# A written bank table, two output projections in step 0 and routing weights spread by DMA, in a scan and expert-attention kernel

### Which function is being tuned?

```python
# layer 1, x: [16, 512, 256]; 16 states per column
xp = x @ W_x.T                                   # 64 columns of dt, 16 of B, 16 of C
dt = softplus(xp[..., :64] @ W_dt.T + b_dt)
h = exp(dt * -exp(A_log)) * h + dt * B * x       # a scan over the 512 rows, per state
y = sum over the states of h * C + x * D_param
# layer 2: 16 experts with heads of 64 columns
rw = gating(x)                                   # [rows, 16] routing weights
q, k, v = sum over e of rw[:, e] * (x @ proj[e]) # one head, mixed from 16 experts
attn = softmax(causal(q @ k.T / 8)) @ v          # [rows, 64]
out = sum over e of (attn * rw[:, e]) @ o_proj[e]
```

### What was edited?

The ring is replaced by a written table, `STEP_USES`, that names the bank of each use. The experts are placed anew: 13, 14 and 15 go into steps 1, 2 and 3 of the next iteration in place of 14 in step 0 and 15 in step 3. The statistics of the input of the prepare stage move from step 0 to step 13 of the iteration before, and the load of that input moves with them. Two output projections stand in step 0. The routing weights are turned by TensorE (4 transposes), written to DRAM and read back spread over the partitions by four DMAs a sequence (2 MB in all); the product is then formed by GpSimd with the columns on the partitions, and the 32 transposes and 8 PSUM copies per sequence fall away. The product of the attention with `v` is formed turned (4 wide matmuls for 10 narrow ones). The negation in the softmax is folded into `q`. The gating is split over steps 4 and 5, the rounding of the normed rows moves, and the semaphore counts that stood ahead of some waits (`stand`) are dropped.

```diff
-EXPERTS_AT = {7: [0, 1], 8: [2], 9: [3], 10: [4], 11: [5, 6], 12: [7], 13: [8, 9], 14: [10, 11], 15: [12, 13]}
-LATE_AT = {0: [14], 3: [15]}
+EXPERTS_AT = {6: [0], 7: [1], 8: [2], 9: [3], 10: [4], 11: [5], 12: [6, 7], 13: [8], 14: [9, 10], 15: [11, 12]}
+LATE_AT = {1: [13], 2: [14], 3: [15]}
-TURN_AT = {0: 0, 1: 1, 3: 2, 5: 3}
-OUT_AT = {1: 0, 2: 1, 4: 2, 6: 3}
+MIX_AT = {1: 2, 2: 3}
+OUT_AT = {0: [0, 1], 4: [2], 5: [3]}
-ALL_USES = bank_uses()
+STEP_USES = [
+    ("output", "op0:2 op1:0"), ("stat", "stat:1"),
+    ("attend", "e13.0:3 e13.1:2"),
...
+ALL_USES = [(use.split(":")[0], stage, int(use.split(":")[1])) for stage, uses in STEP_USES for use in uses.split()]
@@ sync
+                if "attend" in on:
+                    wait_read(e, i, "rw")
...
+                    e.dma_start(rw_rows, rwT[:]).then_inc(rw_stored, 16)
+                    wait(e, rw_stored, (i - 1) * 16)
+                    for k in range(2):
+                        wait_filled(e, i, "pv" if k else "pt23")
+                        for odd in range(2):
+                            rows = rw_rows.rearrange("(j h) t -> h j t", h=2)[odd][:, k * 2 * P:(k + 1) * 2 * P]
+                            e.dma_start(spread_rw[odd * HD:(odd + 1) * HD, k],
+                                        rows.partition_broadcast(HD)).then_inc(rw_spread[k], 16)
@@ gpsimd
-                g.tensor_tensor(mix[:, t % 2], at[:, t, :].unsqueeze(1).broadcast_to([P, NE, HD]),
-                                rwn[:, t, :].unsqueeze(2).broadcast_to([P, NE, HD]),
-                                ALU.mult).then_inc(mixed, 1)
+                g.tensor_tensor(mixT[:, t % 2], atT[:, t * P:(t + 1) * P].unsqueeze(1).broadcast_to([P, KO, P]),
+                                spread_rw[:, t // 2, :, t % 2 * P:(t % 2 + 1) * P], ALU.mult).then_inc(mixed, 1)
@@ scalar
-                        for k in range(2):
-                            what = f"mix{t}.{k}"
-                            empty(i, what, mixT[:, t % 2, 4 * k:4 * k + 4, :],
-                                  shared(what)[:].rearrange("p (c m) -> p c m", c=4))
@@ vector
+            def input_stats(b):
+                dve.wait_ge(x_loaded, (b + 1) * 16)
+                for t in range(T):
+                    ins = w.bn_stats(st[:, t, :], xt[:, t, :])
+                ins.then_inc(x_stats, 1)
...
-                                w.tensor_reduce(mx[:, t:t + 1], shared(f"s{t}")[:, 0:(t + 1) * P], AX_X,
-                                                ALU.max).then_inc(vec_att, 1)
-                                dve.wait_ge(vec_att, step(VEC_ATT, f"mx{t}", b))
-                                w.tensor_scalar(nb[:, t:t + 1], mx[:, t:t + 1], -(HD ** -0.5), None,
-                                                ALU.mult).then_inc(vec_att, 1)
+                                w.tensor_reduce(nb[:, t:t + 1], shared(f"s{t}")[:, 0:(t + 1) * P], AX_X,
+                                                ALU.min).then_inc(vec_att, 1)
...
+                    if n == 13 and -1 <= i < NB - 2:
+                        input_stats(i + 2)
@@ tensor
-            def turn_mix(i, t):
-                pe.wait_ge(mixed, (i - 3) * T + t + 1)
-                for k in range(2):
-                    what = f"mix{t}.{k}"
-                    claim(i, what)
-                    for c in range(4):
-                        e = 2 * (4 * k + c)
-                        ins = m.transpose(shared(what)[:, c * P:(c + 1) * P],
-                                          mix[:, t % 2, e:e + 2, :].rearrange("p e d -> p (e d)"), ident[:])
-                    ins.then_inc(filled(what), 1)
...
-                            for t in range(T):
-                                for j in range(t + 1):
-                                    ins = m.matmul(shared("pv")[:, t * HD:(t + 1) * HD], pt[:, j, t * P:(t + 1) * P],
-                                                   qkv[:, j, 2 * HD:3 * HD], start=j == 0, stop=j == t)
+                            for j in range(T):
+                                ins = m.matmul(shared("pv")[:, j * P:L],
+                                               vv[:, j].rearrange("p h d -> p (h d)"), pt[:, j, j * P:L], start=j == 0, stop=j == T - 1)
```

More of the change, by code:

```diff
@@ L55 @@
+MIX_AT = {1: 2, 2: 3}
+OUT_AT = {0: [0, 1], 4: [2], 5: [3]}
+RESIDUAL_AT = {1: [0, 1], 5: [2], 6: [3]}
 SPAN = {"prepare": (-1, NB), "project": (1, NB), "attend": (2, NB), "output": (3, NB), "stat": (-1, NB + 2)}
[L58 to L92, removed]
@@ L95 @@
-BANKS = 4
-ALL_USES = bank_uses()
+BANKS = 4
+STEP_USES = [
+    ("output", "op0:2 op1:0"), ("stat", "stat:1"),
+    ("attend", "e13.0:3 e13.1:2"),
+    ("attend", "e14.0:0 e14.1:1"), ("project", "xh.0:3 xh.1:2"),
+    ("attend", "e15.0:0 e15.1:1"),
+    ("project", "logit:3"), ("output", "op2:2"),
+    ("output", "op3:0"), ("attend", "q:1 k:2"),
+    ("project", "e0.0:1 e0.1:2"), ("attend", "s0:0 s1:3"),
+    ("prepare", "xn.0:0 xn.1:3"), ("project", "e1.0:1 e1.1:2"),
+    ("attend", "s2:0 s3:3"), ("project", "e2.0:1 e2.1:2"),
+    ("project", "e3.0:1 e3.1:2"), ("prepare", "dtl:0"),
+    ("project", "e4.0:1 e4.1:2"), ("prepare", "dtp.0:3 dtp.1:0 c:1"),
+    ("project", "e5.0:2 e5.1:1"), ("attend", "rw:3 pt1:0 pt0:2"),
+    ("project", "e6.0:1 e6.1:3"), ("attend", "pt23:0"), ("project", "e7.0:2 e7.1:1"),
+    ("attend", "pv:3"), ("project", "e8.0:2 e8.1:1"),
+    ("project", "e9.0:0 e9.1:2 e10.0:1 e10.1:3"),
+    ("project", "e11.0:0 e11.1:2 e12.0:1 e12.1:3"),
+]
@@ L225, in scan_attention_kernel @@
         x2a = sb("x2a", [P, T, D])
-        xhi = sb("xhi", [P, CH, L], F16)
-        xlo = sb("xlo", [P, CH, L], F16)
+        xhi = sb("xhi", [P, 2, CH, L], F16)
+        xlo = sb("xlo", [P, 2, CH, L], F16)
         top8 = sb("top8", [P, T, 8])
@@ L241, in scan_attention_kernel @@
         x2c = late[:, 2 * T * L + T * D:].rearrange("p (t c) -> p t c", t=T)
-        mix = late[:, 0:2 * NE * HD].rearrange("p (k e d) -> p k e d", k=2, e=NE)
+        spread_rw = late[:, 0:2 * T * L].rearrange("p (k j c) -> p k j c", k=2, j=KO)
+        rw_rows = nc.dram_tensor("rw_rows", (NE, L), F32, kind="Internal").ap()
         wraw = late[:, 0:CH * NE * QKV].rearrange("p (h c) -> p h c", h=CH)
@@ L253, in scan_attention_kernel @@
         rwn = sb("rwn", [P, T, NE])
-        at = sb("at", [P, T, HD])
+        rwT = sb("rwT", [NE, L])
+        atT = sb("atT", [P, L])
+        vv = sb("vv", [P, T, 2, HD])
         mixT = sb("mixT", [P, 2, KO, P])
@@ L287, in scan_attention_kernel @@
         rw_kept, rwn_done = sem("rw_kept"), sem("rwn_done")
+        rw_stored, rw_spread = sem("rw_stored"), [sem(f"rw_spread{k}") for k in range(2)]
+        v_twice = sem("v_twice")
         mixed = sem("mixed")
-        passed = sem("passed")
         mb_full = [sem(f"mb{k}_full") for k in range(BANKS)]
@@ L403, in one @@
                     spread(-1, 1)
[L404 to L408, removed]
                 if isinstance(i, int) and i == 0:
@@ L442, in one @@
                     wait_read(e, i, "dtl")
-                    stand(e)
                     for g in range(NS // BG):
                         wait(e, b_spread[g], (i + 1) * 16)
-                        stand(e)
                     e.dma_start(b_rows, dtl[RANK:RANK + NS, :]).then_inc(b_kept, 16)
                     wait(e, b_kept, (i + 2) * 16)
-                    for g in range(NS // BG if not isinstance(i, int) or i >= 0 else 1):
-                        spread(i, g)
+                    spread(i, 0)
+                    if i + 2 < NB:
+                        e.wait_ge(pool_prep, step(POOL_PREP, "yinit", i + 1))
+                        load_x(i + 2)
+                    for g in range(1, NS // BG - 1 if i >= 0 else 1):
+                        spread(i, g)
+                if "attend" in on:
+                    wait_read(e, i, "rw")
+                    for k in range(2):
+                        wait(e, rw_spread[k], (i - 2) * 32)
+                    e.dma_start(rw_rows, rwT[:]).then_inc(rw_stored, 16)
+                    wait(e, rw_stored, (i - 1) * 16)
+                    for k in range(2):
+                        wait_filled(e, i, "pv" if k else "pt23")
[3 more added lines that the diff above has]
+                                        rows.partition_broadcast(HD)).then_inc(rw_spread[k], 16)
+                if "prepare" in on and (not isinstance(i, int) or i >= 0):
+                    spread(i, NS // BG - 1)
             iterations(e, one)
@@ L467, in _ @@
                             pattern=[[-1, P]], channel_multiplier=1).then_inc(pool_const, 1)
-            g.affine_select(out=causal[:], in_=causal[:], compare_op=ALU.is_ge, fill=MASKED, base=0,
+            g.affine_select(out=causal[:], in_=causal[:], compare_op=ALU.is_ge, fill=-MASKED, base=0,
                             pattern=[[-1, P]], channel_multiplier=1).then_inc(pool_const, 1)
@@ L519, in one @@
                             add_c(i, n - 2)
-                    if "output" in on and n in (1, 2):
```

(117 more changed lines are left out.)

110 lines of the change are left out of this document (35 added, 75 removed).

### Where does the old version spend its time?

How to read it: one execution, slowest core, us unless ns; L and a number is a source line. 1 busy time by engine, 2 the same in 40 slices (tenths; PEclk the granted TensorE clock), 3 DMA queues, 4 the chain that set the end, 5 groups by cost and what they waited for, 6 DMA issues and landing times.

```text
span 1613.9 us, 31443 instructions
## 1 busy us (share of the span) xinstructions
PE 1361.8 (84%) x11380; PEld 1188.0 (74%) x11380; DVE 1289.8 (80%) x2871; ACT 941.3 (58%) x2014; POOL 1267.1 (79%) x638
## 2 busy tenths in 40 slices
PE   2345859898998989898998999898898989999997
PEld 1334848778787877878787787878787787878885
DVE  3867888889888888888888898988888888889530
ACT  2666556574757566574756657575756657474212
POOL 3998878897988887998888899788888799786011
PEclk9955979999999999999999999999999999999998
DMA  4231312131130213113130313113021311210101
GB/s 156 89 144 41 131 42 106 41 119 67 40 146 28 119 41 146 41 72 114 41 145 2 145 41 119 67 40 146 33 114 41 145 41 75 98 40 2 40 1 39
DMA packets 40794, 125.02 MB, mean 77 GB/s; under 512 B 6145, under 2 KB 23746, under 8 KB 32194
## 3 DMA queue, kind: packets, MB, share of 16 engines
q1 hardware_dynamic: 40642, 123.03, 20.2%
HBM read 80.03 MB, written 8.91 MB: 55 GB/s over the span
## 4 chain that ended last, share of the span: by engine, by line
PE 56%; DVE 18%; ACT 12%; issue 8%; POOL 4%; DMA 1%; SPq 0%; DVEq 0%; ACTq 0%; POOLq 0%
PE mb L1114 25%; PE mb L1146 12%; DVE h L875 8%; PE hT L1102 8%; ACT ytmp L601 4%; DVE acc L919 3%; PE mb L1123 3%; PE mb L1218 2%; POOL v L482 2%; POOL yside L494 2%; ACT mixT L616 2%; ACT abar L587 2%; PE mb L1252 1%; PE mb L1244 1%; PE mb L1156 1%
## 5 line engine op out<-in xcount | busy, mean ns | idle before, releaser
L875 DVE TENSOR_TENSOR_SCAN h<-abar,v 128x512 f32<-128x512 f32 x512 | 620.1, 1215 | 10.3 <-POOL v L482 10.3
L587 ACT ACTIVATE abar<-dt,negA 128x512 f32<-128x512 f32 x480 | 333.8, 696 | 400.6 <-DVE h L875 400.4
L1114 PE MATMUL mb<-whi,xhi 128*128 128x192 f16 x2048 | 517.4, 253 | 20.2 <-ACT acc L643 15.3
L494 POOL TENSOR_TENSOR yside<-yside,ytmp 128x768 f32<-128x768 f32 x224 | 410.4, 1832 | 155.7 <-ACT ytmp L601 155.3
L482 POOL TENSOR_TENSOR v<-u,bb 128x1024 f32<-128x1024 f32 x224 | 531.0, 2375 | 0.0
L1114 PE MATMUL mb<-wlo,xhi 128*128 128x192 f16 x2048 | 516.5, 252 | 0.0
L1114 PE MATMUL mb<-whi,xlo 128*128 128x192 f16 x2048 | 516.0, 252 | 0.0
L1102 PE MATMUL hT<-ident,h 128*128 128x128 f32 x2048 | 296.9, 291 | 148.4 <-ACT ytmp L601 97.1
L919 DVE SCALAR_TENSOR_TENSOR acc<-mb,rws,acc 128x192 f32<-128x192 f32 x896 | 315.5, 412 | 125.6 <-PE mb L1114 116.5
L1102 PEld LDWEIGHTS hT<-ident,h 128*128 128x128 f32 x2048 | 246.4, 150 | 187.2 <-DVE h L875 150.9
L601 ACT ACTIVATE ytmp<-hT,ccur 128x256 f32<-128x256 f32 x624 | 248.9, 465 | 49.5 <-PE hT L1102 27.8
(11 more groups left out here) (134 smaller groups left out, 1410.4 us busy)
## 6 DMA issues: line engine op xcount, KB each, us to landing
bb<-b_rows SPq DMA_DIRECT2D x64, 1024.0 KB, 6.0
xt<-x_dram SPq DMA_DIRECT2D x16, 512.0 KB, 5.2
dt<-dt_next SPq DMA_DIRECT2D x16, 512.0 KB, 2.9
u<-u_next SPq DMA_DIRECT2D x16, 512.0 KB, 4.1
late<-x2a SPq DMA_DIRECT2D x16, 512.0 KB, 2.9
late<-late SPq DMA_DIRECT2D x16, 512.0 KB, 4.1
out_dram<-outt SPq DMA_DIRECT2D x16, 512.0 KB, 3.0
late<-Wqkv_dram SPq DMA_DIRECT2D x1, 3072.0 KB, 11.2
```

The lines of the kernel that those rows point to most:

```text
L494: g.tensor_tensor(yside[:], y_next[:, 1:4, :] if n == 0 else yside[:], ytmp[:, n % 2], ALU.add).then_inc(added_c, 1)
L587: a.activation(abar[half][:], src[:, half, :], ACT.Exp, scale=negA[:, half, n:n + 1]).then_inc(abar_done, 1)
L875: w.tensor_tensor_scan(h[:, n % 2, half, :], abar[half][:], v[:, n % 4, half, :], 0.0, ALU.mult, ALU.add).then_inc(scan_done, 1)
L1114: ins = m.matmul(dst, s[:, c, t * P:(t + 1) * P], wt[:, c, e * QKV:(e + 1) * QKV], start=j == 0, stop=j == len(parts) - 1)
```

### How long did it take before?

| what | value |
|---|---|
| median of 3 runs | 1616.27 us (1615.85 to 1616.7) |
| profiled execution | 1615.82 us, span 1613.9 us |
| TensorE matmul busy | 1361.8 us, 84% of the span |
| VectorE busy | 1289.8 us, 80% |
| GpSimd busy | 1267.1 us, 79% |
| ScalarE busy | 941.3 us, 58% |
| chain that ended last | PE 56%, DVE 18%, ACT 12%, issue 8%, POOL 4%, DMA 1% |
| DMA, whole execution | 125.02 MB, mean 77 GB/s |

### What was expected?

Near balance, TensorE leading, with the chain through VectorE where an iteration begins; 2.5 us for transposes and 1.4 for first steps, 3.9 of 89 us in some 16 iterations: 1616 - 62 = 1554 us, range 1510 to 1600.

### What happened to the run time?

The kernel now needs 4.7% less time.

The changed kernel takes 1538.6 us (1536.31 to 1545.29, 4 runs) where the kernel before takes 1616.49 us: a ratio of 0.9525, 95% interval 0.9495 to 0.9556, 77 us faster.

A forecast was written before the change was run, and what follows sets the result against it.

The forecast's parts named there:

- TensorE's transposes: The mix's transposes leave TensorE: net some 4 us an iteration, of which 2.5 us counted on the path.
- the first steps: Four input statistics and four expert combines leave VectorE's step 0, two output projections occupy TensorE: 1.4 us an iteration.
- what TensorE lacks is lost mostly where an iteration begins: At iteration start VectorE, busy 22.89 of 24 us, holds the chain; TensorE is busy 80.1 of 89 us.
- The strongest way to the other side: Routing weights through dt's queue make GpSimd's products or next scan wait 6 us an iteration: near 1650 us; slower 0.11.

The follow-up runs named there:

- the mix part: Kernel before with only routing weights turned, written to DRAM, spread by DMA, product formed turned, 32 transposes and 8 PSUM copies a sequence gone: 1598.98 us, 0.9907.

### Why the time came out inside the range, by other terms than the sum

The kernel got faster, as forecast, and 1538.6 us lies inside 1510 to 1600 us, 15 us below the 1554 us named. The sum that led there was mostly wrong, and that it came so close is luck. It held 40 us for TensorE's transposes and 22 us for the first steps. Measured were 15 us for the transposes' part, 40 us for a change of order that the sum didn't hold, and 22 us for all the rest.

**The main cause is the order of step 11, which the sum didn't hold.** Projecting expert 5 ahead of the turns of the softmax, in banks that do not hold dt, gives 40 of the 77 us when it alone is done in the kernel before (1575.98 us, 0.9751). TensorE stood there 2.2 us an iteration until VectorE had read dt out of a bank; in the 8 us from the end of that wait its granted clock averaged 0.65 and 0.89, and VectorE, which adds up the experts before the next scan, stood 3.6 us in the step. With the order changed alone, an iteration falls from 92.2 to 88.8 us and the clock in the step is 1.00. Of the 3.4 us, half is idle time of TensorE that went and half the same work done at a higher clock; what the shorter wait, the clock or VectorE's earlier scan would each give alone wasn't separated.

The Trainium skill, TensorE: Matmul & The Clock Gate, section "A second HAM failure mode: psum-queue depth-cycling", tells of a bf16 kernel that cycles through PSUM banks, and whose short idle gaps between groups of matmuls swing the clock between half and full rate. This trace agrees in kind, with one gap of 2.2 us in place of many short ones: with the gap 0.65, without it 1.00 in the same step.

**The step that failed: that what TensorE lacks is lost mostly where an iteration begins.** It was read from one window in which VectorE was busy 22.89 of 24 us; but TensorE was busy 22.42 us of that window, so only 1.6 of its 8.9 idle us lay there. The first 17 us of an iteration, in the kernel before:

```profile
756.10:773.00 16.90, 12.79 (x77) 10.52 (x75) 15.25 (x42) 9.23 (x20) 13.81 (x8) 0.90 0.01 3
```

They hold 4.1 of the 8.9 idle us, so the start is the largest place but under half, and it wasn't where the gain lay: the 2.2 us in step 11 brought 40 us, everything besides them and the mix part 22. The chain had the wait of step 11 in it, but it wasn't counted.

**Counting 2.5 us an iteration for TensorE's transposes** was the mis-sized term. The 4 us net of work did go: 3.6 us by the trace. But with the mix part alone, an iteration got 0.4 us shorter, since TensorE's idle time rose from 8.9 to 12.1 us; the kernel gained 15 us, where 2.5 us in 16 iterations had been counted as 40, and about half of the gain came after the last sequence's scan had begun. With the order of step 11 changed too, the mix part took nothing off an iteration (88.8 us with and without it) and 12.4 us off the end. Turned round, 32 idle transposes a sequence put into the changed kernel cost 20 us, and only 0.4 us an iteration while scans run. The most loaded engine, 90% busy, wasn't the limit.

**1.4 us an iteration for the first steps**, 22 us in 16 iterations, fits what is left: 77 less the 55 us that the mix part and the order of step 11 give together (1560.58 us). It fits as a sum only. In the profiled executions the changed kernel is 0.9 us an iteration ahead of the one with these two parts (87.9 against 88.8, in the changed kernel's longest run), and 9 us ahead before the ten iterations begin. What is left also holds the rest of the bank table, the split gating, the folded negation and the dropped semaphore counts, none of which was tried alone. Moving expert 13 alone back costs 21 us, the statistics alone 33 to 39, the two output projections alone 45: more together than the 22 that all of it brings. The last two, put back into a table written for the others, open a wait of their own, for the bank of the output projection (4.5 us an iteration in place of 2.5) and for the scan (5.0 in place of 1.0); with expert 13 back, TensorE's waits move but its idle time does not grow (9.5 us an iteration against 9.6). How the 22 us divide isn't settled.

**The strongest way to the other side** was that GpSimd's products or the next scan come to wait for the routing weights, read back spread through the one queue that also moves dt. The queue did get longer: landings of dt rose from 2.9 to 7.1 us. But the products waited 3.5 us for the weights in ten iterations, and leaving the spread out gained some 6.5 us, with overlapping intervals.

### What carries over to other kernels?

In a pipeline of several loaded engines, as here, look for the wait at which two engines stand together before the engine with the most work: taking 3.6 us of work off an engine that was 90% busy shortened an iteration by 0.4 us, and moving one independent projection in front of a wait shortened it by 3.4. When banks are handed out by turns, look which use gets a bank whose reader is slow, and give independent work other banks ahead of it. Judge the parts of a schedule by doing each alone in the old kernel as well: put back singly into the new one, the parts here cost some 20 to 79 us each (20 for the transposes as idle work, 79 for the order of step 11), far more together than the 77 that the whole brings.

### What did the runs show of the hardware?

An iteration with the same work has two lengths, and the clock goes with them. Two neighbours in the changed kernel (windows), and in each the 12 us around the same two waits:

```profile
547.70:634.10 86.40, 76.31 (x672) 66.31 (x671) 77.79 (x175) 55.24 (x119) 79.88 (x40) 1.00 0.35 111
634.10:722.80 88.70, 79.36 (x672) 68.95 (x671) 77.84 (x174) 55.30 (x119) 80.58 (x40) 0.96 0.34 110
580.00:592.00 12.00, 7.82 (x75) 6.87 (x76) 7.21 (x18) 10.19 (x26) 10.25 (x5) 1.00 0.35 132
667.00:679.00 12.00, 7.67 (x56) 6.30 (x57) 6.28 (x14) 8.96 (x24) 10.23 (x6) 0.86 0.35 132
```

The same 672 matmuls take 76.31 us at a granted clock of 1.00 and 79.36 us at 0.96, in iterations of 86.4 and 88.7 us, while the busy times of VectorE and ScalarE agree within 0.1 us. In both, TensorE waits 2.24 us for `qT` and 2.35 us for `acc` in the 12 us shown; in the first it stays at 2.4 GHz (1.00) and in the second the clock falls (0.86). So a wait of this length does not lower the clock each time; what decides it, these rows don't show.

GpSimd's product in the kernel before:

```profile
L504 POOL TENSOR_TENSOR late<-at,rwn 128x1024 f32<-128x1024 f32 x64 | 121.8, 1906 | 38.9 <-ACT at L616 21.1
```

This product of 128x1024 elements took 1906 ns while its weights stood still for 64 elements each, and 2361 ns with weights spread over memory, like its other products of two tensors (2362 ns): 1.8 us more a sequence. Whether it is the still operand that made the first one fast wasn't tried.
